# Expert loop entry of an attention and mixture-of-experts kernel: splits, scratch, tile table and bias products in another order

### What is the reference?

```python
def ffn(x, w1, b1, w2, b2, wr, br):              # x is 2048 x 256 after the norm
    logits = xf @ wr + br
    topk_vals, topk_idx = jax.lax.top_k(logits, 2)
    gates = softmax(topk_vals)
    h = gelu(einsum('nd,edh->enh', xf, w1) + b1[:, None, :])
    y = einsum('enh,ehd->end', h, w2) + b2[:, None, :]
    c = einsum('eh,ehd->ed', gelu(b1), w2) + b2
    c_sum = c.sum(axis=0)
    out = einsum('nk,nkd->nd', gates, y_sel - c_sel + c_sum)

x = x + attention(layernorm(x), ctx, ctx, wq, wk, wv, wo)   # correlation by FFT, top 6 lags
x = x + ffn(layernorm(x), w1, b1, w2, b2, wr, br)
```

### Which lines change?

VectorE takes over the low part of w1 for tiles 0 and 1 from GpSimd. The scratch for the experts' bias product (`gelu_b1_w2`) holds two experts in place of four and lies in the last part of the hidden tile, so ScalarE waits for it at the last quarter of tile 1 in place of the first; some tiles of the attention part lie elsewhere. The second tile table is computed in two parts, the second of them after `pass_meta(2)` and the intake of tile 4. `unmoved`, TensorE's bias products, goes ahead of the first transpose. VectorE splits w1 of tile 2 ahead of `route(3)`, ScalarE's `exp_gap(3)` goes ahead of the gelus of tile 1, and half of the scatters of sequence 1 go ahead of `rsqrt(2)` on GpSimd.

```diff
@@ -151,14 +151,10 @@
         cs = place("ctx_ring", [P, 2, NI, D])
         cwo = place("ctx_wo", [P, DC, 2, D])
         vwo = place("value_wo", [P, DC, 2, D])
-        mixt = place("mix_t", [P, DC, P])
-        wv_s = place("wv_s", [P, DC, D])
-        wo_s = place("wo_s", [P, DC, D])
         b1rows = place("b1rows", [E * HC, P])
         gam = place("gelu_b1", [P, E * HC])
         gamhi = place("gelu_b1_hi", [P, E * HC], F32R)
         gamlo = place("gelu_b1_lo", [P, E * HC], F32R)
-        w2stage = place("w2_stage", [P, 2, 2, D])
         stats = place("stats", [P, NI, 6])
         mv = place("mean_var", [P, NI, 2])
         rstd = place("rstd", [P, NI, 1])
@@ -173,6 +169,11 @@
         hit = place("hits", [P, DC, KTOP, DH])
         mix16 = place("mix16", [P, DC, DH])
         mix = place("mix", [P, DC, P])
+        wv_s = place("wv_s", [P, DC, D])
+        wo_s = place("wo_s", [P, DC, D])
+        mixt = place("mix_t", [P, DC, P])
+        end_mixt = at[0]
+        w2stage = place("w2_stage", [P, 2, 2, D])
         xs = place("residual_ring", [P, 2, NI, D])
         corr = place("corr", [P, DC, L])
         xt2 = nc.alloc_sbuf_tensor_at("xhat_t", [P, DC, L], F32, offset=at[0] - DC * L * 4)
@@ -199,9 +200,10 @@
         assert at[0] - NS * D * 4 <= start_pay + NI * ROW * 4
         end_b = at[0]
 
-        at[0] = end_hhi - HC * TS * 4
-        ck = place("gelu_b1_w2", [P, E, D])
-        assert at[0] <= end_hhi
+        at[0] = end_hhi - 2 * D * 4
+        assert end_mixt - (2 * DC * D + DC * P) * 4 <= at[0]
+        ck = place("gelu_b1_w2", [P, 2, D])
+        assert at[0] == end_hhi
         assert max(end_a, end_b) <= nc.sbuf_usable_end
 
         ps = stack.enter_context(nc.psum_tensor("banks", [P, 8, L], F32))
@@ -416,15 +418,6 @@
                             in_=pay[:, r, i, :], in_offset=None, bounds_check=ROWS - 1,
                             oob_is_err=True).then_inc(s_scat[r], 16)
 
-            def split_w1(t, r):
-                if t == 0:
-                    pool.wait_ge(s_table, 1)
-                e = pool.value_load(table[0:1, 0, bass.ds(t, 1)], min_val=0, max_val=E - 1)
-                pool.wait_ge(s_w1hi, 2 * t + 2)
-                for c in range(DC):
-                    nc.gpsimd.tensor_tensor(w1lo[:, r, c, :], w1raw[:, bass.ds(e, 1), c, :].rearrange("p a h -> p (a h)"),
-                                            w1hi[:, r, c, :].bitcast(F32), ALU.subtract).then_inc(s_w1lo, 1)
-
             step(nc.gpsimd.memset(mhalf[:, :, :], -0.5))
             step(nc.gpsimd.memset(hold[:, :], 0.0))
             rsqrt(0, mv, vare, rstd, nmr, s_mv, s_rstd, s_xn)
@@ -445,11 +438,12 @@
                     if b + 2 != 2:
                         fold_ctx(b + 2)
                     load_w1(b + 2)
-                if b == B - 1:
-                    split_w1(0, 0)
+                if b >= B - 2:
                     scatter(b - 1, (0,))
                 rsqrt(b, mv2, vare2, rstd2, nmr2, s_mv2, s_rstd2, s_xhat)
-                if 0 < b < B - 1:
+                if b == B - 2:
+                    scatter(b - 1, (1,))
+                elif 0 < b < B - 2:
                     scatter(b - 1)
 
 
@@ -477,7 +471,6 @@
             def tile(t, r, turn):
                 add_rows(t, r)
 
-            split_w1(1, 1)
             scatter(B - 2, (1,))
             scatter(B - 1)
 
@@ -612,9 +605,9 @@
             def round_h(t, r, q, first):
                 n = len(slots(t)) * P
                 two = slice(2 * q, 2 * q + 2)
-                if q == 0 and isinstance(t, int) and t == 1:
+                if q == KF - 1 and isinstance(t, int) and t == 1:
                     act.wait_ge(s_kb, 1)
-                elif q == 0 and not first:
+                if q == 0 and not first:
                     act.wait_ge(s_f2, chunks(t - 1))
                 act.wait_ge(s_gelu, HC * t + 2 * q + 2)
                 nc_act(hhi[:, r, two, 0:n], hs[:, two, 0:n], ACT.Copy).then_inc(s_hhi, 1)
@@ -710,8 +703,8 @@
             gelus(0, 0, True, range(HC - 2, HC))
             split_w1(2, 0)
             split_x(2, 0)
+            exp_gap(B - 1)
             gelus(1, 1)
-            exp_gap(B - 1)
             split_w1(3, 1)
             split_x(3, 1)
             gelus(2, 0)
@@ -825,9 +818,10 @@
                 dve.wait_ge(s_xres[b % 2], 16 * (b // 2 + 1))
                 xb = xs[:, b % 2, :, :].rearrange("p i d -> p (i d)")
                 v.tensor_tensor(xb, ps[:, ATT:ATT + 2, :].rearrange("p a n -> p (a n)"), xb, ALU.add).then_inc(s_x1, 1)
-                if b == B - 1:
-                    row_shift(0)
-                    split_w2(4 * E - 1)
+                if b < B - 1:
+                    stats_x1(b)
+
+            def stats_x1(b):
                 dve.wait_ge(s_x1, b + 1)
                 moments(b, xs[:, b % 2, :, :], stats2, mv2, s_rstd2, s_mv2)
 
@@ -921,7 +915,7 @@
                 step(v.tensor_tensor(taken[:, 0:E], upto[:, 1:E + 1], upto[:, 0:E], ALU.subtract))
                 v.memset(taken[:, E:E + 1], 0.0).then_inc(s_table, 1)
 
-            def second_table():
+            def second_table_counts():
 
                 step(v.tensor_tensor(fillrow[:, :], counts[:, :], const("REGION", 1)[:, 0:E], ALU.add))
 
@@ -951,6 +945,9 @@
 
                 step(v.tensor_tensor(jump[:, 0:E], whole[:, 0:E], taken[:, 1:E + 1], ALU.subtract))
                 step(v.tensor_scalar(jump[:, 0:E], jump[:, 0:E], -float(TS), float(REGION), ALU.mult, ALU.add))
+
+            def second_table_rows():
+
                 write_table(EARLY, ND, TS)
                 step(v.tensor_scalar(cut[:, 0:1], taken[:, 0:1], float(TS), -float(EARLY * TS), ALU.mult, ALU.add))
                 v.tensor_tensor(table[:, 1, EARLY:ND], tbf[:, 2, EARLY:ND],
@@ -997,6 +994,11 @@
 
             def split_w1(t, r):
 
+                if isinstance(t, int) and t == 0:
+                    dve.wait_ge(s_table, 1)
+                    dve.wait_ge(s_cross, 2 * B)
+                if isinstance(t, int) and t == 1:
+                    dve.wait_ge(s_dfull, use_of["front", B - 1, 3] + 1)
                 e = dve.value_load(table[0:1, 0, bass.ds(t, 1)], min_val=0, max_val=E - 1)
                 dve.wait_ge(s_w1hi, 2 * t + 2)
                 for c in range(DC):
@@ -1044,21 +1046,27 @@
                     shift_y(t - 1)
                 pass_meta(t, r)
 
-            def row_shift(half):
-
-                dve.wait_ge(s_ck, 2 * half + 2)
-                if half == 0:
-                    dve.wait_ge(s_b2, 16)
-                flat = "p e d -> p (e d)"
-                es = slice(2 * half, 2 * half + 2)
-                v.tensor_tensor(ck[:, es, :].rearrange(flat), ps[:, CB[half], :], kb[:, es, :].rearrange(flat),
+            flat = "p e d -> p (e d)"
+
+            def row_shift_first():
+
+                dve.wait_ge(s_ck, 2)
+                dve.wait_ge(s_b2, 16)
+                v.tensor_tensor(ck[:, :, :].rearrange(flat), ps[:, CB[0], :], kb[:, 0:2, :].rearrange(flat),
                                 ALU.add).then_inc(s_cka, 1)
-                if half == 0:
-                    return
-                dve.wait_ge(s_cka, 2)
-                v.tensor_tensor(kb[:, :, :], kb[:, :, :], ck[:, :, :], ALU.subtract)
-                step(v.tensor_reduce(csum[:, :], ck[:, :, :].rearrange("p e d -> p d e"), X, ALU.add))
-                v.tensor_tensor(kb[:, :, :], kb[:, :, :], csum[:, :].unsqueeze(1).broadcast_to((P, E, D)), ALU.add).then_inc(s_kb, 1)
+
+            def row_shift():
+
+                dve.wait_ge(s_ck, 4)
+                dve.wait_ge(s_cka, 1)
+                step(v.tensor_tensor(kb[:, 2:4, :].rearrange(flat), ps[:, CB[1], :], kb[:, 2:4, :].rearrange(flat), ALU.add))
+                step(v.tensor_tensor(kb[:, 2:4, :], kb[:, 2:4, :], ck[:, :, :], ALU.add))
+                step(v.tensor_tensor(csum[:, :], kb[:, 2, :], kb[:, 3, :], ALU.add))
+                total = csum[:, :].unsqueeze(1).broadcast_to((P, 2, D))
+                v.tensor_tensor(kb[:, 2:4, :], total, ps[:, CB[1], :].rearrange("p (e d) -> p e d", e=2),
+                                ALU.subtract).then_inc(s_cka, 1)
+                step(v.tensor_tensor(kb[:, 0:2, :], kb[:, 0:2, :], ck[:, :, :], ALU.subtract))
+                v.tensor_tensor(kb[:, 0:2, :], kb[:, 0:2, :], total, ALU.add).then_inc(s_kb, 1)
 
             v.memset(evens[:, 0, 0:P], 0.0).then_inc(s_zero, 1)
             v.memset(lg[:, :, :], -3.0e38)
@@ -1089,6 +1097,8 @@
                     choose(b - 1)
                 if b == 0:
                     fold_ctx_early(2)
+                if b == B - 1:
+                    split_w1(0, 0)
                 split_w2(4 * b + 1)
                 if b + 2 < B:
                     fold_x(b + 2)
@@ -1097,42 +1107,54 @@
                     v.tensor_tensor(gamlo[:, :], gam[:, :], gamhi[:, :].bitcast(F32), ALU.subtract).then_inc(s_gamlo, 1)
                 if b:
                     route(b - 1)
-                split_w2(4 * b + 2)
-                if b == B - 1:
```

(41 more changed lines are left out.)

### What does the profiler show before the change?

One profiled execution on the slowest core, in us unless ns is written; L12 is line 12 of the kernel. 1 busy time (PEld: TensorE's weight loads), 2 busy tenths in 40 slices (PEclk: granted clock), 3 DMA queues, 4 the chain that ended last, 5 costly groups with the idle time before them and its releaser, 6 DMA issues.

```text
span 383.3 us, 8188 instructions
## 1 busy us (share of the span) xinstructions
PE 348.8 (91%) x2463; PEld 325.0 (85%) x2464; DVE 255.0 (67%) x651; ACT 217.9 (57%) x438; POOL 174.9 (46%) x220
## 2 busy tenths in 40 slices
PE   7899999999899799576999999999999999998770
PEld 7788698688597699576999999999999999998660
DVE  4556689598798879589465655666656666577540
ACT  1533647536346394936666786666866668746320
POOL 3480712827547683175553345532355323553431
PEclk9999999999999899969899999999999999999896
DMA  8961354346234622024622233212322213311200
GB/s 276 391 211 54 105 192 164 112 165 194 84 110 141 206 73 84 30 98 102 131 52 27 44 55 55 42 27 39 55 50 42 31 24 41 43 20 22 25 4 0
DMA packets 25819, 34.69 MB, mean 91 GB/s; under 512 B 2976, under 2 KB 22336, under 8 KB 25792
## 3 DMA queue, kind: packets, MB, share of 16 engines
q0 software_dynamic: 7664, 12.67, 16.1%
q1 hardware_dynamic: 13776, 17.48, 14.1%
q10 hardware_dynamic: 4352, 4.20, 3.8%
HBM read 22.17 MB, written 12.56 MB: 91 GB/s over the span
## 4 chain that ended last, share of the span: by engine, by line
PE 77%; issue 6%; POOL 4%; DVE 4%; DMA 4%; ACT 2%; SPq 0%; POOLq 0%; DVEq 0%; ACTq 0%
PE banks L1377 9%; PE banks L1378 9%; PE banks L1379 9%; PE banks L1361 8%; PE banks L1362 8%; PE banks L1363 8%; PE banks L1189 7%; PE banks L1164 3%; PE banks L1212 3%; PE banks L1337 2%; PE banks L1358 2%; PE banks L1359 2%; POOL rows_by_expert L414 1%; DMA ctx_ring<-in_ctx 1%; PE banks L1202 1%
## 5 line engine op out<-in xcount | busy, mean ns | idle before, releaser
L995 DVE TENSOR_TENSOR hidden_lo<-hidden,hidden_hi 128x512 fp32r<-128x512 f32 (+1 forms) x76 | 50.4, 674 | 50.8 <-ACT hidden_hi L620 50.8
L1361 PE MATMUL banks<-xhat_hi,w1hi 128*128 128x256 f32 x256 | 75.1, 293 | 9.9 <-issue 9.9
L1377 PE MATMUL banks<-w2hi,hidden_hi 128*128 x280 | 78.8, 281 | 1.2 <-DVE hidden_lo L995 1.2
L1378 PE MATMUL banks<-w2lo,hidden_hi 128*128 x280 | 79.2, 283 | 0.0
L1379 PE MATMUL banks<-w2hi,hidden_lo 128*128 x280 | 79.2, 283 | 0.0
L463 POOL TENSOR_TENSOR y_gated<-y_shifted,gates_tile 128x256 f32<-128x256 f32 x35 | 30.8, 880 | 96.0 <-DVE y_shifted L1012 92.5
L1362 PE MATMUL banks<-xhat_lo,w1hi 128*128 128x256 f32 x256 | 73.8, 288 | 0.0
L1363 PE MATMUL banks<-xhat_hi,w1lo 128*128 128x256 f32 x256 | 73.6, 288 | 0.0
L472 POOL DMA_INDIRECT out<-y_gated,tokens_tile x35 | 57.0, 1627 | 15.9 <-issue 15.9
L633 ACT ACTIVATE hidden<-banks,b_tile 128x256 f32<-128x256 f32 x128 | 53.3, 467 | 15.9 <-PE banks L1363 15.9
L1361 PEld LDWEIGHTS banks<-xhat_hi,w1hi 128*128 128x128 f32 x256 | 50.4, 197 | 10.3 <-issue 10.3
(11 more groups left out here) (216 smaller groups left out, 665.2 us busy)
## 6 DMA issues: line engine op xcount, KB each, us to landing
rows_in<-rows_by_expert SPq DMA_DIRECT2D x16, 261.0 KB, 3.6
w1raw<-in_L_ffn_w POOLq DMA_DIRECT2D x4, 1024.0 KB, 6.1
w_stage<-in_L_ffn_w ACTq DMA_DIRECT2D x16, 256.0 KB, 3.2
x_ring<-in_x SPq DMA_DIRECT2D x4, 512.0 KB, 5.6
ctx_ring<-in_ctx SPq DMA_DIRECT2D x4, 512.0 KB, 4.6
residual_ring<-in_x SPq DMA_DIRECT2D x4, 512.0 KB, 7.5
out<-residual_ring SPq DMA_DIRECT2D x4, 512.0 KB, 2.6
rows_by_expert<-blank_row SPq DMA_DIRECT2D x6, 261.0 KB, 4.3
```

The lines of the kernel that those rows point to most:

```text
L995: v.tensor_tensor(hlo[:, r, two, 0:n], hs[:, two, 0:n], hhi[:, r, two, 0:n].bitcast(F32), ALU.subtract).then_inc(s_hlo, 1)
L1361: mm(dst, w1hi[:, r, c, w], xhi[:, r, c, :], start=(c == 0), stop=False)
L1377: mm(dst, hh, whi, start=(h == 0), stop=False)
L1378: mm(dst, hh, wlo, start=False, stop=False)
```

### How long did it take before?

| what | value |
|---|---|
| time, median of 3 runs | 383.79 us (383.74 to 384.29) |
| profiled execution, its own time | 385.25 us |
| its span | 383.3 us |
| busy: PE / DVE / ACT / POOL | 348.8 / 255.0 / 217.9 / 174.9 us |
| mean granted TensorE clock | 0.969 of full |
| granted clock 0.50 in the windows | 128 to 131, 162 to 166, 183 to 185 us |
| w1lo of a tile on VectorE / on GpSimd | 2.35 / 5.10 us |
| rows_in load, issue to landing, median | 3.6 us |
| addition to the output, issue to landing, median of two | 4.0 us |

### What was expected?

TensorE was taken to bound the kernel; 156.2 + 15.4 + 4.0 = 175.6 us, then 1.2, 4.5 and 10.3 + 3.6 us gave tile 5 at 195.2 us, handing back the entry gain: 384.8 us, range 380.5 to 388.0.

### Faster or slower?

New time over old: 1.0127, so slower.

| kernel | time, median | ratio to before, 95% interval |
|---|---|---|
| before | 383.77 us (383.74 to 384.29, 4 runs) | |
| changed | 388.53 us (387.92 to 390.14, 4 runs) | 1.0127 (1.0095 to 1.0159) |

The changed kernel is slower by 1.3%. Its profiled execution took 387.92 us, with a span of 386.1 us; that of the kernel before took 385.25 us, with a span of 383.3 us. Granted clock 0.965 against 0.969 of full; busy PE 348.7, DVE 250.2, ACT 218.4, POOL 167.7 us. TensorE does the same work in nearly the same busy time; what changed is where it stands still.

What follows compares the result with a forecast made beforehand.

Steps and rivals of the forecast that it cites:

- the gain at the entry: Three TensorE gaps (2.68, 6.89, 3.00 us) plus half clock, some 17 us together; the change removes most of it.
- From the first scatter of sequence 3 to the second addition's issue: Chain to tile 5, ahead of pass_meta(2): 15.4 us from 156.2 us, before the addition lands.
- Metadata, split and the table's second part: Chain to tile 5 after the landing: 1.2 us for tile 4's metadata and split, 4.5 us for the second part.
- From the table to the issue of tile 5: Padding between the finished second table and the issue of tile 5's rows: 10.3 us (187.61 against 177.33 before).
- the end of route(3): Sequence 3's routing on VectorE, expected to end near 155.4 us, where its rows released the scatter at 161.6 before.
- the filled first gap of TensorE: At the entry: the bias products fill the 2.68 us gap for tile 0's rows.
- up to 1 us for this: Half of sequence 1's scatters ahead of rsqrt(2) can push route(3) back by up to 1 us.
- The clock: At tile 5, after over 10 us idle, TensorE restarts at half clock, costing 1.8 us.
- 0 to 2 us for both: At tile 5, TensorE restarts, in effect, 0 to 2 us later than before the change.
- Its likeliest sign: Whole kernel: slower, chance 0.48, against 0.34 faster and 0.18 within 0.2%.
- down(2) near 181 us: Ahead of tile 5's transpose: TensorE finishes down(2) near 181 us instead of 195.
- The strongest contrary case: VectorE routes sequence 3 about 3 us sooner, table done by 176 us, kernel about 380 us; chance of faster 0.34.

### Why was the prediction wrong?

**Main cause.** The change puts the second part of the second tile table behind `pass_meta(2)`, which waits until the additions of tile 0 to the output have landed. Everything that makes tile 5 ready hangs on the table: four padding blocks, their landing, then the load. TensorE, having filled its old gaps, finished down(2) near 185 us and stood 12.37 us until tile 5 came at 197.29. With the table's second part alone put back beside its first, the changed kernel took 378.1 us in place of 388.5 (ratio to before 0.987 against 1.013), and that gap was gone, although two other stalls of nearly 3 us each, ahead of the transposes of xhat, stayed. With that part alone moved in the kernel before, it took 392.7 us against 384.1, with a new gap of 9.46 us at the same place. The rest of the change together is thus a gain of 1.3%, and the place of the table costs 2.6%.

**What held.** The prediction expected the gain at the entry to be handed back at tile 5, through this same chain, and most of its terms were close. From the first scatter of sequence 3 to the second addition's issue it had 15.4 us; 159.82 to 175.99 is 16.2. The landing was put at 4.0 us and VectorE's wait for it ended 3.7 us after the issue. Metadata, split and the table's second part were put at 5.7 us and took 5.7 (179.71 to 185.37). From the table to the issue of tile 5 it had 10.3 us, copied from before; it was 8.7. The load was put at 3.6 us, and TensorE started 3.2 us after its issue.

**What failed: the start of the chain.** The prediction put the end of route(3), in which VectorE places the rows of sequence 3 by expert, at 155.4 us; it ended at 159.0. This term alone is 3.6 us, and the other terms together gave 1.5 back: tile 5 came at 197.3 us and not at 195.2.

The prediction does not say how it came to 155.4; it names the filled first gap of TensorE as what brings sequence 3 forward. With VectorE's later work as it was, 155.4 would have needed the logits of sequence 3 to start on TensorE near 141.3 us (an estimate: 144.89 less 3.6). They started at 144.89 us, 1.25 us later than before (143.64). The logits need xhat(3), the normed rows of that sequence, and xhat(3) hung little on TensorE's gaps: in the kernel before, TensorE already waited for ScalarE's normed rows ahead of these transposes. There GpSimd had the factors ready at 137.5 us and ScalarE, behind gelus that follow TensorE's first up, took them at 138.7. An earlier TensorE could thus have brought xhat(3) some 1.2 us forward (an estimate from these two times), not 2.3.

```profile
140.81 1.09 PE L1250 MATMUL banks<-constants,rows_ring 128*128 128x128 f32 x8 [0.16 <-ACT rows_ring L501]
```

In the changed kernel they start at 142.06 us. What its trace shows on the way:

- Four scatters now stand ahead of rsqrt(2), GpSimd's four operations that make the factors for the second norm of sequence 2. It starts at 110.46 us in place of 108.64, and the transposes of xhat(2) start 1.2 us later (114.66 for 113.49). The prediction allowed up to 1 us for this. The idle time of 2.84 us ahead of them is not the cost: in this execution TensorE was done with the work before them 1.7 us sooner. Where the table's second part stood ahead of the waits for GpSimd, with the same order up to here, they started at 114.86 us with 1.28 us of idle time.
- TensorE reached xhat(3) sooner, because the bias products no longer stand between the first up and that transpose, but xhat(3) was no sooner: it needs GpSimd's rsqrt(3) and ScalarE's 2.07 us. Rsqrt(3) took 3.9 us instead of 2.0; two of its operations took 1.23 and 1.87 us instead of 0.24 and 1.04 while VectorE split w1 of tile 1. ScalarE stood 1.30 us for it.
- VectorE took 12.1 us from the logits to the end of route(3), against 15.2 before. Its wait of 4.41 us for ScalarE's `exp_gap(3)` is gone, but the low part of w1 of tile 2 (2.35 us) now stands directly ahead of route(3), on this path. So route(3) ended 1.8 us sooner than before in spite of the later logits. What this split costs here is read from the order alone; no run moves it back.

```profile
159.73 0.17 DVE L877 TENSOR_SCALAR den<-exp_gap 128x4 f32<-128x4 f32 x1 [4.41 <-ACT exp_gap L591]
...
154.75 2.35 DVE L1005 TENSOR_TENSOR w1lo<-w1raw,w1hi 128x1024 fp32r<-128x1024 f32 x2
```

The first line is of the kernel before, the second of the changed one. All this is read from single traces, and two executions of one order differ here: the kernel before with only the table's second part moved has the order of the kernel before up to this point, and issued the first scatter of sequence 3 at 160.31 us, where the other trace has 161.62. The miss of 3.6 us is larger than that, the 1.25 us of the logits is not.

The Trainium skill, "SBUF — State Buffer", section "Who interferes with whom", states that a VectorE instruction with two SBUF inputs contends with a GpSimd instruction that reads SBUF, the later one blocked until the first is done. The trace agrees: the 1.23 us operation, issued 0.09 us behind VectorE's, ended at 137.2 us, about where the first of the two instructions in VectorE's 2.36 us did. The kernel before shows the other order: two VectorE products of 128x16 in route(2), issued while GpSimd split w1, took 2.20 us, against 0.26 us in the changed kernel, and ended at 127.7 us, 0.1 us behind GpSimd's split.

**The clock.** After 12.37 us idle the granted clock was 0.50 until between 201 and 202 us, some 4.4 us from 197.3; after the three gaps of the kernel before, of 2.68, 6.89 and 3.00 us, TensorE worked 2.8, 3.1 and 3.6 us at half clock (until 131.1, 168.7 and 185.7 us). At half clock 4.4 us of work is 2.2 us lost; 1.8 us was forecast.

```profile
200.00:201.00 1.00, 1.00 (x7) 0.50 0.66 216
201.00:202.00 1.00, 1.00 (x8) 0.67 0.07 15
202.00:203.00 1.00, 1.00 (x11) 1.00 0.00 0
```

The columns are stretch, us, PE busy, clock, DMA share, GB/s. From tile 6 on the shift is constant: its rows are split at 211.87 us, against 207.78, 4.1 us later. In the profiled executions 1.3 us of it came back towards the end of the kernel (TensorE's idle time behind 200 us was 5.0 us before and 3.9 us after), so the spans differ by 2.8. The medians differ by 4.8 us: the profiled execution of the kernel before was 1.5 us above its median, that of the changed kernel 0.6 us below. What these 2.1 us are, the traces do not show.

**The sum.** 2.1 us for tile 5's arrival (197.3 against 195.2), 2.2 us for the clock: 4.3 us. The prediction had 0 to 2 us for both, took about 1 for its 384.8 us, and ended its range at 388.0, 0.5 us below what was measured. Its likeliest sign was right, its size too small, even at the upper end of its own sum: start of the chain 3.6 us too early, clock 0.4 us too cheap, the rest 1.5 us too dear. It also had TensorE done with down(2) near 181 us; that was 184.9 us, and it changed nothing, since TensorE waited for tile 5 either way.

**The strongest contrary case** was a table done by 176 us and a kernel of about 380 us. It did not come: in this order the second part of the table began only after the additions had landed, at 179.7 us. The kernel with the second part put back, its table done at 172.9 us, took 378.1.

**What stays open.** With the table's second part ahead of `shift_y(1)` and `pass_meta(2)` the gap at tile 5 was 5.07 us and the median 382.5 us, 2 us above what was expected; its runs spread from 379.4 to 385.0, and the trace is of the fastest. Putting all scatters of sequence 1 behind rsqrt(2) removed the 2.84 us stall and gained nothing (389.6 us). In its trace, of one of the two executions of 390.7 us, the next stall grew to 3.29 us and half clock followed; the two of 388.5 us gained nothing either, and have no trace. What both stalls cost together, with xhat brought forward for both, was not measured, nor was the place of the split of w1 of tile 2 ahead of route(3).

### What carries over to other kernels?

When a change fills the gaps of the limiting engine, find its next fixed rendezvous (here the first load that hangs on a late table) and work out that chain from its own start, with every engine it passes. A small serial computation placed behind an unrelated wait on an in-order engine takes on that wait: look for what the engine waits on between the old place and the new, and keep table or address work, which releases long DMA chains, ahead of waits for results. A start time within such a chain is not shifted by a gap removed on the limiting engine when another engine holds it (here xhat(3), which came from GpSimd and ScalarE); follow the slowest of its inputs, on each engine.

### What did the runs show of the hardware?

A stall of about 3 us stood near a switch of the granted clock, and the outcome was not the same each time. After 2.84 us idle in the changed kernel, at 114.66 us, the clock stayed full. After 2.96 us idle, at 142.06, the eight transposes took 1.09 us at full clock, and the clock fell to 0.50 only near 147.1 us, with TensorE busy since 144.9. After 2.97 us idle in the changed kernel with the table's second part moved ahead of `shift_y(1)` and `pass_meta(2)`, the same eight took 1.96 us at 0.50. After 3.29 us in the changed kernel with all scatters of sequence 1 behind rsqrt(2), half clock lasted more than 10 us, with TensorE busy.

```profile
146.00:147.00 1.00, 1.00 (x11) 1.00 0.37 134
147.00:148.00 1.00, 1.00 (x8) 0.53 0.00 0
148.00:150.00 2.00, 2.00 (x11) 0.50 0.00 0
150.00:155.00 5.00, 5.00 (x43) 0.95 0.00 0
```

These are stretches of the changed kernel, in the columns stretch, us, PE busy, clock, DMA share, GB/s: the work of 147 to 150 us ran at half clock though TensorE had no idle time in it. The transposes of tile 5 show the two levels as well, 1.11 us after the long gap and 0.60 us where none stood ahead. The first is 1.2 GHz, the second 2.4 GHz.
